# Attention of a small ViT block: six heads on 102 rows become three heads on each of two row halves

**Profiler page.** The page is one execution under the profiler, slowest core; times in us unless marked ns, Lnnn a source line. Parts: engine busy times, 40 slices in busy tenths (PEclk is TensorE's granted clock), DMA queues, the critical chain, the costliest instruction groups (busy, mean ns, idle before and its releaser), DMA issues.

```text
span 79.6 us, 2484 instructions
## 1 busy us (share of the span) xinstructions
PE 74.0 (93%) x1013; PEld 64.8 (81%) x1013; DVE 49.1 (62%) x146; ACT 34.7 (44%) x79; POOL 14.1 (18%) x46
## 2 busy tenths in 40 slices
PE   4999999999999999999999999999999999998800
PEld 4999999896989999889877899879987798686400
DVE  4700398912789052797678548886395967999620
ACT  0003999600005905807941964268766564113100
POOL 2000008120005204000000000000033732761150
PEclk9999999999999999999999999999999999999997
DMA  2899999940030540123630002035353000000574
GB/s 16 296 410 301 323 318 296 330 138 0 0 111 10 52 43 6 27 85 32 57 111 6 8 0 98 9 36 58 32 59 33 0 0 0 0 8 3 132 174 112
DMA packets 17614, 7.42 MB, mean 93 GB/s; under 512 B 14194, under 2 KB 16740, under 8 KB 17604
## 3 DMA queue, kind: packets, MB, share of 16 engines
q1 hardware_dynamic: 16116, 4.86, 28.4%
q10 hardware_dynamic: 1408, 2.26, 8.9%
q0 software_dynamic: 80, 0.15, 0.6%
HBM read 5.62 MB, written 1.65 MB: 91 GB/s over the span
## 4 chain that ended last, share of the span: by engine, by line
PE 83%; DVE 9%; issue 1%; POOL 1%; POOLq 1%
PE ps L825 14%; PE ps L759 10%; PE ps L889 8%; PE ps L819 8%; PE ps L740 6%; PE ps L860 6%; PE ps L909 6%; PE ps L873 5%; PE ps L748 5%; PE ps L733 5%; PE ps L904 5%; PE ps L808 2%; DVE stats L479 2%; PE ps L799 1%; POOL out_patch L211 1%
## 5 line engine op out<-in xcount | busy, mean ns | idle before, releaser
L825 PE MATMUL ps<-hnT,wqk 96*128 96x256 f32 (+3 forms) x48 | 11.5, 382 | 0.0
L825 PEld LDWEIGHTS ps<-hnT,wqk 96*128 96x128 f32 (+1 forms) x48 | 8.7, 189 | 1.4 <-issue 0.3
L366 ACT ACTIVATE kdb<-ps,small 64x256 f32<-64x256 f32 x16 | 6.2, 464 | 7.9 <-PE ps L825 7.9
L759 PE MATMUL ps<-first,x_sb 128*128 128x192 f32 x48 | 8.2, 329 | 0.0
L287 POOL TENSOR_TENSOR rstd<-ve,mhalf 128x2 f32<-128x2 f32 (+1 forms) x4 | 3.0, 744 | 28.1 <-DVE ve L488 28.1
L733 PE MATMUL ps<-idle 128*128 128x128 f32 x38 | 6.9, 346 | 1.0 <-DVE idle L639 1.0
L759 PEld LDWEIGHTS ps<-first,x_sb 128*128 128x128 f32 x48 | 7.8, 196 | 0.1
L278 POOL TENSOR_TENSOR rstd<-ve,mhalf 128x2 f32<-128x2 f32 (+1 forms) x5 | 3.4, 682 | 24.3 <-DVE ve L488 24.3
L733 PEld LDWEIGHTS ps<-idle 128*128 128x128 f32 x38 | 6.2, 250 | 1.6 <-DVE idle L639 1.0
L889 PE MATMUL ps<-vd,pT 102*32 102x102 f32 x256 | 7.3, 254 | 0.0
L909 PE MATMUL ps<-wox,oT 96*128 96x213 f32 (+1 forms) x32 | 6.8, 349 | 0.0
(11 more groups left out here) (115 smaller groups left out, 132.1 us busy)
## 6 DMA issues: line engine op xcount, KB each, us to landing
x_sb<-x_in ACTq DMA_DIRECT2D x1, 768.0 KB, 10.0
x_sb<-x_in SPq DMA_DIRECT2D x1, 768.0 KB, 12.3
v_scratch<-v_sb SPq DMA_DIRECT2D x4, 192.0 KB, 2.0
vd<-v_scratch SPq DMA_DIRECT2D x24, 32.0 KB, 2.8
out_patch<-fin SPq DMA_DIRECT2D x6, 96.0 KB, 2.3
first<-first_in SPq DMA_DIRECT2D x1, 448.0 KB, 5.0
first<-first_in ACTq DMA_DIRECT2D x1, 448.0 KB, 6.0
x_sb<-x_in SPq DMA_DIRECT2D x1, 384.0 KB, 7.4
```

Source lines behind the costliest of these rows:

```text
L366: sc.activation(patch_places(kdb[:, s, n]), by_image(qbB[64:P, 0:TOK]), ACT.Copy, scale=mask[0:64, n:n + 1])
L759: last = pe.matmul(embedB[s][:, t], patches[s][:, k, t:TOK:2], wtok[:, k], start=(k == 0), stop=(k == KC - 1))
L825: last = pe.matmul(dst[:, 0:n], wqk[0:C + c, c, col * P:(col + 1) * P], hnT[0:C + c, c, tokens(s):tokens(s) + n], start=(c == 0), stop=(c ...
```

**Starting point.**

- time, median of 3 runs: 81.49 us (81.35 to 81.57)
- the profiled execution's own time: 81.47 us
- its span: 79.6 us
- granted TensorE clock, mean of the core: 0.993 of full speed
- busy: PE matmul / PE weight load: 74.0 us (93%) / 64.8 us (81%)
- busy: VectorE / ScalarE / GpSimd: 49.1 us (62%) / 34.7 us (44%) / 14.1 us (18%)
- chain that ended last: PE 83%, DVE 9%

**Task.**

```python
h = patchify(x) @ W + b + pos_emb                     # (64, 16, 192)
h = concat([broadcast(cls_tok), h], axis=1)           # (64, 17, 192)
q, k, v = split_heads(layernorm(h) @ w_qkv.T + b_qkv) # 12 heads of 16
attn = softmax((q * HD ** -0.5) @ k.T + 1.0)          # 17 x 17 per image and head
h = h + (attn @ v) @ w_out.T + b_out
# the tree: 21 logits per token, a path of 10 steps, gelu, a weighted sum of 21 rows
h = h + tree(layernorm(h) @ weights_in.T) @ weights_out
```

**Patch.** Heads are held in groups of three. A tile of probabilities keeps heads 0 to 2 of its half of the width in rows 0 to 50 and heads 3 to 5 in rows 64 to 114, and each of these halves is multiplied with its own 51 columns of values (three heads of 16, and three columns for the sums); that makes 32 smaller matmuls of 16. Heads 8 to 11 now use all 128 rows: the first tile of the stage in rows 0 to 63, the second in rows 64 to 127. To get them there, their keys and queries are projected by matmuls of 64 columns into the two halves (`project_rest`). So each score matmul of heads 8 to 11 of the second tile moves from the lower row half to the upper one, and the scores of a stage fill two PSUM banks. The class column is put behind each tile of the first stage, so that both halves get one. The subtraction of the maxima becomes four instructions a stage, the division by the sums two for each `normalise`. Banks are dealt anew, and some waits go with them: the second attention matmul of stage 1 now waits for the last subtraction of maxima (`dif_ready`). The order of calls on every engine stays as it is.

```diff
-KR = NT * HC
+HG = 3
+R3 = NT * HG
+KR = 64 + R3
...
-VW = C + HC
+VC = HG * HD
+VW = VC + HG
+CLS, T1 = P, P + B
...
+HC8 = HB16 * NT
+BW = QH * NT
...
-        hnT = sb("hnT", [C + 1, 2, ST * TOK + B])
+        hnT = sb("hnT", [C + 1, 2, ST * TOK + B + 1])
         qa = sb("qa", [P, ST, QPAD])
-        qb = sb("qb", [64, ST, QPAD])
-        kclsb = sb("kclsb", [64, 1])
+        qb = sb("qb", [P, ST, HC8 + 16])
...
-        kdb = sb("kdb", [64, ST, QH, SC])
+        kdb = sb("kdb", [P, ST, QH, HC8])
...
-        dif = sb("dif", [P, 2, Q * SB * NT])
-        ex = sb("ex", [P, 2, 4, KR])
-        rinv = sb("rinv", [P, 2, 4 * HC])
+        dif = sb("dif", [P, 2, 4, H * NT])
+        ex = sb("ex", [P, 2, 4, 2, 64])
+        rinv = sb("rinv", [P, 2, 8 * HG])
...
-        kaB, qaB, qbB = ps[:, 7], ps[:, 5], ps[:, 6]
-        scB = ps[:, 2:5, 0:SB * NT]
+        kaB, qaB = ps[:, 5], ps[:, 7]
+        kbB, qbB = ps[:, 6, 0:P + 1], ps[:, 6, 256:256 + P + 1]
+        scB = ps[:, 2:4, 0:6 * BW]
         pTB = [ps[:, 6], ps[:, 1]]
-        attB = [ps[:, b, 0:4 * VW].rearrange("p (g w) -> p g w", w=VW) for b in (7, 0)]
-        oTB = [ps[:, 5], ps[:, 1]]
-        outB = ps[:, 4, 0:2 * E].rearrange("p (t e) -> p t e", t=2)
-        lastB = [ps[:, 5, 0:E], ps[:, 2, 0:E]]
-        clsoB = ps[:, 5, 0:E]
+        att4, att2 = [ps[:, b:b + 2].rearrange("p u (m z) -> p (u m) z", z=P) for b in (4, 2)]
+        oTB = [ps[:, 7], ps[:, 1]]
+        outB = ps[:, 0, 0:2 * E].rearrange("p (t e) -> p t e", t=2)
+        lastB = [ps[:, 5, 0:E], ps[:, 3, 0:E]]
+        clsoB = ps[:, 4, 0:E]
...
+        def att_at(s, i):
+            return att2[:, :, 0:VW] if s and i else att4[:, :, 64 * i:64 * i + VW]
+
+        def tile(s, t):
+            a = TOK * s + B + 1 if s else t * B
+            return slice(a + t * P, a + (t + 1) * P)
...
             def copy_keys(s):
                 sc.wait_ge(pe_q, s + 1)
+                if s == 0:
+                    sc.wait_ge(mask4_ready, 1)
                 for n in range(QH):
-                    sc.activation(patch_places(kdb[:, s, n]), by_image(qbB[64:P, 0:TOK]), ACT.Copy, scale=mask[0:64, n:n + 1])
+                    sc.activation(half_places(kdb[:, s, n]), half_images(kbB[:, 0:P]), ACT.Copy, scale=mask4[:, n:n + 1])
...
-                shifted = dif[:, s % 2].rearrange("p (q g r) -> p g q r", q=Q, g=4)
-                sc.activation(ex[:, i].rearrange("p (g c) (h k) -> p g (c h k)", g=2, k=NT).rearrange("p g (q r) -> p g q r", q=Q),
-                              shifted[:, 2 * i:2 * i + 2], ACT.Exp, bias=1.0).then_inc(exp_done, 1)
+                sc.activation(ex[:, i].rearrange("p m u z -> p (m u) z")[:, :, 0:R3],
+                              dif[:, s % 2, 2 * i:2 * i + 2].rearrange("p g (m r) -> p (g m) r", r=R3), ACT.Exp, bias=1.0).then_inc(exp_done, 1)
...
             def row_maxima(s):
                 dve.wait_ge(pe_sc, s + 1)
-                scores = scB.rearrange("p q (h k) -> p q h k", k=NT)
-                after(dve.tensor_reduce(out=smax[:].rearrange("p (q h) -> p q h", q=Q), in_=scores, axis=AX.X, op=ALU.max))
+                scores = scB.rearrange("p u (h k) -> p u h k", k=NT)
+                after(dve.tensor_reduce(out=smax[:].rearrange("p (u h) -> p u h", u=2), in_=scores, axis=AX.X, op=ALU.max))
 
             def shift_scores(s):
                 if s >= 2:
                     dve.wait_ge(exp_done, 2 * (s - 1))
-                dve.tensor_tensor(dif[:, s % 2].rearrange("p (q h k) -> p q h k", q=Q, k=NT), scB.rearrange("p q (h k) -> p q h k", k=NT),
-                                  smax[:].rearrange("p (q h) -> p q h", q=Q).unsqueeze(3).to_broadcast([P, Q, SB, NT]),
-                                  ALU.subtract).then_inc(dif_ready, 1)
+                top = smax[:].rearrange("p (u g h) -> p u g h", u=2, h=QH)
+                for u in range(2):
+                    for gs, banks, h0 in ((slice(0, 4), slice(0, 4), QH * u), (slice(2 * u, 2 * u + 2), slice(4, 6), 2 * QH)):
+                        n = gs.stop - gs.start
+                        last = dve.tensor_tensor(dif[:, s % 2, gs].rearrange("p g (h k) -> p g h k", k=NT)[:, :, h0:h0 + QH],
+                                                 scB[:, u].rearrange("p (g h k) -> p g h k", h=QH, k=NT)[:, banks],
+                                                 top[:, u, banks].unsqueeze(3).to_broadcast([P, n, QH, NT]), ALU.subtract)
+                last.then_inc(dif_ready, 1)
 
             def normalise(s, i):
                 dve.wait_ge(pe_att, 2 * s + i + 1)
-                after(dve.reciprocal(rinv[:, i].rearrange("p (g h) -> p g h", h=HC), attB[i][:, :, C:VW]))
+                found = att_at(s, i)
+                after(dve.reciprocal(rinv[:, i].rearrange("p (m h) -> p m h", h=HG), found[:, :, VC:VW]))
                 if s:
                     dve.wait_ge(pe_oT, 2 * (s - 1) + i + 1)
-                dve.tensor_tensor(att[:, i].rearrange("p g (c h d) -> p (g c) h d", c=2, d=HD),
-                                  attB[i][:, :, 0:C].rearrange("p g (h d) -> p g h d", d=HD),
-                                  rinv[:, i].rearrange("p (g h) -> p g h", h=HC).unsqueeze(3).to_broadcast([P, 4, HC, HD]),
-                                  ALU.mult).then_inc(att_ready, 1)
+                merged = att[:, i].rearrange("p g (x u h d) -> p (g x) u h d", x=2, u=2, d=HD)
+                inverse = rinv[:, i].rearrange("p (u m h) -> p u m h", u=2, h=HG)
+                for u in range(2):
+                    last = dve.tensor_tensor(merged[:, :, u], found[:, 4 * u:4 * u + 4, 0:VC].rearrange("p m (h d) -> p m h d", d=HD),
+                                             inverse[:, u].unsqueeze(3).to_broadcast([P, 4, HG, HD]), ALU.mult)
+                last.then_inc(att_ready, 1)
...
             def project_tokens(s, dst, col):
-                n = TOK if s else TOK + 1
                 for c in range(2):
-                    last = pe.matmul(dst[:, 0:n], wqk[0:C + c, c, col * P:(col + 1) * P], hnT[0:C + c, c, tokens(s):tokens(s) + n], start=(c == 0), stop=(c == 1))
+                    if s == 0:
+                        moving = hnT[0:C + c, c, 0:2 * T1].rearrange("p (t q) -> p t q", t=2)[:, :, 0:P + 1]
+                        last = pe.matmul(dst[:, 0:2 * (P + 1)], wqk[0:C + c, c, col * P:(col + 1) * P], moving, start=(c == 0), stop=(c == 1))
+                    else:
+                        moving = hnT[0:C + c, c, tile(s, 0).start:tile(s, 1).stop]
+                        last = pe.matmul(dst[:, 0:TOK], wqk[0:C + c, c, col * P:(col + 1) * P], moving, start=(c == 0), stop=(c == 1))
+                return last
+
+            def project_rest(s, dst, col):
+                n = P if s else P + 1
+                for c in range(2):
+                    for t in range(2):
+                        a = tile(s, t).start
+                        last = pe.matmul(dst[64 * t:64 * t + 64, 0:n], wqk[0:C + c, c, col:col + 64], hnT[0:C + c, c, a:a + n],
+                                         start=(c == 0), stop=(c == 1))
                 return last
...
             def queries(s):
                 project_tokens(s, qaB, 0)
-                project_tokens(s, qbB, 2).then_inc(pe_q, 1)
+                project_rest(s, kbB, 2 * P + 64)
+                project_rest(s, qbB, 2 * P).then_inc(pe_q, 1)
...
-                for g in range(4):
-                    for q, base, queries_at, keys_at in ((0, 0, qa, kda), (1, 64, qa, kda), (2, 0, qb, kdb)):
+                def heads_0_to_7(g):
+                    for u in range(2):
                         for j in range(4):
                             a = (4 * g + j) * NT
-                            last = pe.matmul(scB[32 * j:32 * j + 32, q, g * QH * NT:(g + 1) * QH * NT],
-                                             queries_at[base:base + 64, s, a:a + 32], keys_at[base:base + 64, s, :, a:a + NT], start=True, stop=True)
-                last.then_inc(pe_sc, 1)
+                            pe.matmul(scB[32 * j:32 * j + 32, u, g * BW:(g + 1) * BW],
+                                      qa[64 * u:64 * u + 64, s, a:a + 32], kda[64 * u:64 * u + 64, s, :, a:a + NT], start=True, stop=True)
+
+                def heads_8_to_11(g):
+                    for t in range(2):
+                        for j in range(4):
+                            a = (4 * g + j) * NT
+                            last = pe.matmul(scB[32 * j:32 * j + 32, t, (4 + g) * BW:(5 + g) * BW],
+                                             qb[64 * t:64 * t + 64, s, a:a + 32], kdb[64 * t:64 * t + 64, s, :, a:a + NT], start=True, stop=True)
+                    return last
+                heads_0_to_7(0)
+                heads_0_to_7(1)
+                heads_8_to_11(0)
+                heads_0_to_7(2)
+                heads_0_to_7(3)
+                heads_8_to_11(1).then_inc(pe_sc, 1)
 
             def turn_probs(s, i):
                 pe.wait_ge(exp_done, 2 * s + i + 1)
...
                 if s >= 2 and i:
```

(141 more changed lines are left out.)

**Estimate beforehand.** TensorE was taken to bound the kernel to 66 us. Savings of 0.7 us (scores) and 2.0 us (attention), against 0.7 us (projections) and 0.5 us (VectorE), summed to -1.5 us: 80.0 us, range 78.5 to 82.2.

**Outcome.** Run time went up by 3.9%.

| | before | after |
|---|---|---|
| time, median | 81.47 us (81.35 to 81.57, 4 runs) | 84.81 us (83.87 to 85.2, 4 runs) |
| ratio to before, 95% interval | | 1.0386 [1.032, 1.0452] |
| profiled execution: time / span | 81.47 / 79.6 us | 84.57 / 82.8 us |
| granted TensorE clock, mean | 0.993 | 0.991 |
| TensorE matmul records | 1013 | 1317 |

A forecast was written before the change was run, and what follows sets the result against it.

The forecast's parts named there:

- TensorE bounds the kernel to 66 us: From the warm-up to 66 us, TensorE's matmul pieces set the time, by rows and columns, with a small fixed cost.
- Eight attention calls save 2.0 us: Attention product: if row halves overlap, eight records of 51 columns replace eight of 102; 2.0 us saved over eight calls.
- Four score calls save 0.7 us: Scores of the four stages: twelve records in a row half instead of sixteen; 0.7 us saved together.
- Projections in two halves and the switches between tile shapes cost 0.7 us: Projections of four stages: two switches each to half-width tiles, 0.14 us or less apiece, taken as 0.7 us lost.
- VectorE's chain of maxima, subtraction and division gives back 0.5 us: Subtraction becomes four instructions and stage 1's second attention call waits for it; about 0.5 us lost.
- The other side: Small-matmul issue limits at 12.3 ns each: attention call 0.79 us, scores save nothing, 82.3 us; chance of slower 0.28.

**Why the prediction was wrong.**

**The main cause.** The kernel became slower because its doubled attention calls make TensorE run out of instructions. The attention in halves of three heads issues 512 more matmul and weight-load instructions, the projections 96 more. TensorE's program arrives in packets of 16,384 bytes, one for 256 instructions (in each of the five kernels measured there are as many packets as full blocks of 256 records), and the changed kernel stands still four times where a block of 256 ends: 0.55 to 0.99 us from matmul to matmul, 2.37 us of idle time out of the 3.33 us by which TensorE's work, from the third patch projection to the third output projection, grew. A call with a pause takes 1.28 to 1.75 us and one without it 0.71 to 0.74, so the pauses cost 3.1 us in all, an estimate from these calls. The pauses come at 1217, 1729, 2241 and 2497 instructions. With 128 instructions put ahead of the program (89.04 us) two pauses were left, before other matmuls, but at 1729 and 1985 instructions, that is again at 193 plus a multiple of 256; with six heads at a time put back alone they vanished (83.04 us, from 84.81); and the kernel before, given 512 nearly empty matmul and load instructions, got two of them, 256 apart (84.45 us, from 81.33). Each of the eight pauses in these traces ends 1.27 to 1.46 us after such a packet has landed. Why a packet comes when it does, and not earlier, wasn't tried.

The page "Runtime: NRT & Kernel Launch" of the Trainium skill, section "Instruction fetch mechanics", says that instructions are refilled in blocks of 16 KiB, which are 256, and that the cost of crossing a block is mostly hidden. The block of 256 agrees with these traces to the instruction; the hiding holds for the kernel before, which had no pause, and not for the changed one.

The kernel before was already near the edge: between its records 1217 and 1473 it went through a block in 3.49 us (49.02 to 52.51 us) and began the next 1.39 us after its packet had landed, about the time after which the paused blocks start (1.27 to 1.46 us).

Point by point:

- *TensorE bounds the kernel to 66 us.* Right, and so everything added to its stream shows in the time.
- *Eight attention calls save 2.0 us, since the row halves overlap.* This is the step that failed: the saving was sized too high, and the arrival of twice as many instructions had no term in the sum. The halves do overlap: the first 32 matmul records of a call start within 0.21 us, where 32 records of twice the columns took 0.66 us before. But the other 32 take 0.39 to 0.40 us, 12 ns each on average, so an undisturbed call takes 0.71 to 0.74 us in place of 0.84. That is 0.1 us saved, not 0.25. With the pauses the eight calls took 8.95 us where they had taken 6.73: 2.2 us more, not 2.0 us less.
- *Four score calls save 0.7 us, since the longest row half falls from sixteen records to twelve.* They saved 0.25 us: 1.12 us in place of 1.18. Here too the first 32 records start in 0.25 us and the other 64 in 0.73, against 0.33 and 0.70 before: only the first third became faster. "TensorE: Matmul & The Clock Gate" of the Trainium skill, section "The mechanism", tells of a reorder window that is 64 deep, out of which weight loads are pulled ahead of matmuls; 32 matmuls and their 32 loads are 64, which agrees with where the pace breaks. No run here shows that this window is what breaks it.
- *Projections in two halves and the switches between tile shapes cost 0.7 us.* The mechanism was right and the size too small: the projections cost 0.86 us, and the pieces behind small tiles (values, turning of hn, turning of probabilities) another 0.53 us, 1.4 us in all.
- *VectorE's chain of maxima, subtraction and division gives back 0.5 us.* It gave back nothing. The subtraction grew by 0.19 us and the division by 0.06 us, yet TensorE waits for VectorE nowhere between the warm-up and the tree. Nor did the profile before show such a wait: there the division itself had waited 0.30 us for TensorE.
- *The other side, that issue of small matmuls limits: 0.79 us for an attention call, nothing saved in the scores, 82.3 us.* By its prices this was the better account (0.71 to 0.74 us for an undisturbed call and 1.12 us for a stage's scores measured, where the forecast comes to about 0.6 and 1.0). It priced an instruction at 12.3 ns of issue alone, and so lacked the arrival of the program, whose pauses were 2.37 us.

**What to carry to other kernels.**

Count instructions, not only columns, when a matmul is split: in seven of the eight pauses of these traces TensorE had gone through the 256 instructions ahead of them in 1.3 to 3.3 us (in the eighth, in 4.0 us). Blocks that passed without a pause took 3.5 us or more, but for one of 3.2 us with six heads put back, so there is no sharp limit between the two. To find such a wait, number the engine's records and look whether the idle times that the profile puts down to "issue" are 256 apart; a few instructions added ahead of the stretch move them. And before a packed call of many small matmuls is costed by its first records, look at the pace of the later ones in a call that is already there.

**What the runs showed of the hardware that was not expected.**

- The pace of small matmuls on parts of the array broke after 32 records in a call: 6.7 ns from one start to the next, then 12 ns on average: 0.06 to 0.09 us for the next two records and 10 to 11 ns for each later one (51 rows, 51 columns, 32 columns of weights).
- With the program shifted by 128 instructions, one pause was 2.57 us from matmul to matmul, and its packet began 3.4 us after the previous block of instructions had (in the other seven pauses from 0.3 us before its start to 2.1 us after it). Transfers kept the DMA engines 45 to 52% busy then; whether they held the packet up wasn't tried.
- In that run TensorE was busy for 0.07 of the 2 us from 57 to 59 us, and the granted clock went from 1.00 to 0.50, that is from 2.4 to 1.2 GHz, from 58.45 to 65.28 us. The four pieces behind the paused call took 5.56 us (1.02, 0.85, 2.84, 0.85), against 2.90 us (0.57, 0.44, 1.45, 0.44) for the same four in the changed kernel: this pause cost a second time, in one run. In the changed kernel itself the clock stayed at 1.00 through all four pauses.
